# Value projection moved into mid step, masks added after the scores, narrower diagonal tiles

### What is the reference?

```python
c1 = conv_same(elu(x), W1, b1)               # 3x3, 128 -> 128
a, b = split(conv_same(c1, W2, b2), 2)       # 3x3, 128 -> 256
c3 = a * sigmoid(b)
f = c3.reshape(B, 4096, 128)
q, k, v = f @ Wq + bq, f @ Wk + bk, f @ Wv + bv      # widths 4, 4, 16
dot = einsum('bnd,bmd->bnm', q, k) / 4
mask = tril(ones((4096, 4096)), -1)          # strictly below the diagonal
dot = dot - (1.0 - mask) * 1e10
e = exp(dot - max(dot, axis=-1)) * mask
atten = einsum('bnm,bmd->bnd', e / (sum(e) + 1e-10), v)
out = x + c3 + tile(atten, 8) @ W3 + b3
```

### What was edited?

The value projection of chunk s moves from behind the last slot to slot 22 and writes to bB in place of bS; VectorE adds the bias to it there as well. The waits that tied it to the score banks go, and the query projection at slot 23 waits for VectorE's read instead.

The additive masks of diagonal tiles were the first matmul into a bank (start=True), over the whole width for the exponent pairs, with the scores accumulated onto them. Now the scores come first, and the mask is accumulated onto them only over the columns where it isn't all zero. In the second exponent pair of a diagonal block (in all but the first chunk of an image) the first 256 queries, which are masked throughout, are left out of the matmuls, of exp and of the weighted sums.

```diff
+def first_query(g, i):
+    return 2 * P if i == 2 * lc(g) + 1 and lc(g) > 0 else 0
...
-            mask_k = sa("mask_k", [P, CHUNK + 3 * P], BF16)
+            mask_k = sa("mask_k", [P, CHUNK], BF16)
...
             def project(g):
                 pe.wait_ge(S["c3h_ready"], g + 1)
                 pe.wait_ge(S["c3l_ready"], g + 1)
+                pe.wait_ge(S["v_ready"], g + 1)
+                three(psum[:, bB, :], sqh[:, Q_, :], sql[:, Q_, :], c3h[:], c3l[:], True, True)
+                three(psum[:, bC, :], sqh[:, K_, :], sql[:, K_, :], c3h[:], c3l[:], True, True).then_inc(S["qk_mm"], 1)
+
+            def project_values(g):
+                pe.wait_ge(S["c3_ready"], g + 1)
                 if chunk_ok(g - 3):
                     pe.wait_ge(S["o_ready"], g - 2)
-            def project_values(g):
-                if g >= 1:
-                    pe.wait_ge(S["s_drained"], pairs_before(g))
                 for t in range(TILES):
-                    last = mm(psum[:, bS, t * G32:(t + 1) * G32], c3[:, t * P:(t + 1) * P], wv32[:], start=True, stop=True)
+                    last = mm(psum[:, bB, t * G32:(t + 1) * G32], c3[:, t * P:(t + 1) * P], wv32[:], start=True, stop=True)
                 last.then_inc(S["v_mm"], 1)
...
             def max_rows(g):
-                pe.wait_ge(S["v_ready"], min(g + 2, NG))
...
             def score_pair(g, i):
-                              start=not diag, stop=True, skip_group_check=diag)
-                last.then_inc(S["s_filled"], 1)
+                              start=True, stop=True)
+                if not diag:
+                    last.then_inc(S["s_filled"], 1)
...
+            def score_mask(g, i):
                 tp, kc = divmod(i, lc(g) + 1)
                 if kc == lc(g):
                     for a in range(2):
                         t = 2 * tp + a
                         width = 2 * (tp + 1) * P
-                        mm(psum[:, max_bank(g, i) + a, t * P:width], identb[:], mask_q[:, 0:width - t * P], start=True, stop=False, skip_group_check=True)
+                        last = mm(psum[:, max_bank(g, i) + a, t * P:width], identb[:], mask_q[:, 0:width - t * P], start=False, stop=True, skip_group_check=True)
+                    last.then_inc(S["s_filled"], 1)
...
             def exp_free(g, i):
-                if i // 2 == lc(g):
-                    for a in range(2):
-                        o = (TILES - 1 - (2 * (i % 2) + a)) * P
-                        mm(psum[:, exp_bank(g, i) + a, :], identb[:], mask_k[:, o:o + CHUNK], start=True, stop=False)
             def exp_pair(g, i):
-                    last = mm(psum[:, exp_bank(g, i) + a, :], kop[rows_, kslot(key), (t0 + a) * P:(t0 + a + 1) * P], qop[rows_, g % 3, :],
-                              start=kc != lc(g), stop=True)
-                last.then_inc(S["t_filled"], 1)
+                    last = mm(psum[:, exp_bank(g, i) + a, w0:], kop[rows_, kslot(key), (t0 + a) * P:(t0 + a + 1) * P], qop[rows_, g % 3, w0:],
+                              start=True, stop=True)
+                if not diag:
+                    last.then_inc(S["t_filled"], 1)
+
+            def exp_mask(g, i):
+                if i // 2 == lc(g):
+                    t0 = 2 * (i % 2)
+                    w0 = first_query(g, i)
+                    for a in range(2):
+                        end = (t0 + a + 1) * P
+                        last = mm(psum[:, exp_bank(g, i) + a, w0:end], identb[:], mask_k[:, 4 * P - (end - w0):4 * P], start=False, stop=True, skip_group_check=True)
+                    last.then_inc(S["t_filled"], 1)
...
             def attend(g, n):
                 for q in range(4):
-                    last = mm(psum[q * G32:(q + 1) * G32, bP, :], vaug[:, (key % VSLOTS) * TILES + q, :], prob[:, (e + q // 2) % 4, q % 2, :],
-                              start=n == 0, stop=n == lc(g), tile_position=(0, q * G32))
+                    w0 = first_query(g, 2 * n + q // 2)
+                    last = mm(psum[q * G32:(q + 1) * G32, bP, w0:], vaug[:, (key % VSLOTS) * TILES + q, :], prob[:, (e + q // 2) % 4, q % 2, w0:],
+                              start=n == 0, stop=n >= lc(g) - q // 2, tile_position=(0, q * G32), skip_group_check=w0 > 0)
...
                             exp_pair(ce, i)
+                        if score:
+                            score_mask(cm, i)
+                        if exps:
+                            exp_mask(ce, i)
...
+                    if u == 22 and s < NG:
+                        project_values(s)
                     if u == 23 and s < NG:
                         project(s)
-                if s < NG:
-                    project_values(s)
-                elif s < NG + 2:
+                if NG <= s < NG + 2:
                     attention_out(cy)
...
-                a(prob[:, e % 4], psum[:, exp_bank(g, i):exp_bank(g, i) + 2, :], ACT.Exp).then_inc(S["exp_done"], 1)
+                w0 = first_query(g, i)
+                a(prob[:, e % 4, :, w0:], psum[:, exp_bank(g, i):exp_bank(g, i) + 2, w0:], ACT.Exp).then_inc(S["exp_done"], 1)
...
+                        if u == 22:
+                            dve.wait_ge(S["v_mm"], s + 1)
+                            if s >= 3:
+                                dve.wait_ge(S["pv_done"], pairs_before(s - 2) // 2)
+                            src = psum[:, bB, 0:TILES * G32].rearrange("p (t d) -> p t d", d=G32)[:, :, 0:DV]
+                            v0 = (s % VSLOTS) * TILES
+                            tt(vaug[:, v0:v0 + TILES, 0:DV], src, bv_rep[:], ALU.add).then_inc(S["v_ready"], 1)
```

More of the change, by code:

```diff
@@ L438, in project @@
                 pe.wait_ge(S["c3l_ready"], g + 1)
-                if chunk_ok(g - 3):
-                    pe.wait_ge(S["o_ready"], g - 2)
+                pe.wait_ge(S["v_ready"], g + 1)
                 three(psum[:, bB, :], sqh[:, Q_, :], sql[:, Q_, :], c3h[:], c3l[:], True, True)
@@ L444, in project_values @@
             def project_values(g):
-                if g >= 1:
-                    pe.wait_ge(S["s_drained"], pairs_before(g))
+                pe.wait_ge(S["c3_ready"], g + 1)
+                if chunk_ok(g - 3):
+                    pe.wait_ge(S["o_ready"], g - 2)
                 for t in range(TILES):
-                    last = mm(psum[:, bS, t * G32:(t + 1) * G32], c3[:, t * P:(t + 1) * P], wv32[:], start=True, stop=True)
+                    last = mm(psum[:, bB, t * G32:(t + 1) * G32], c3[:, t * P:(t + 1) * P], wv32[:], start=True, stop=True)
                 last.then_inc(S["v_mm"], 1)
@@ L464, in max_rows, with score_free @@
                 last.then_inc(S["m_mm"], 1)
+            def score_free(g, i):
+                if i == 0:
+                    pe.wait_ge(S["q_ready"], g + 1)
+                    pe.wait_ge(S["k_ready"], g + 1)
+                    if g >= 1:
+                        pe.wait_ge(S["mq_ready"], g)
+                elif g == NG - 1:
+                    if i >= 2:
+                        pe.wait_ge(S["s_drained"], pairs_before(g) + i - 1)
+                    else:
+                        pe.wait_ge(S["o_ready"], g - 2)
+                else:
+                    pe.wait_ge(S["s_drained"], pairs_before(g) + i)
             def score_pair(g, i):
@@ L519, in exp_pair @@
                 key = g - lc(g) + kc
+                diag = kc == lc(g)
+                w0 = first_query(g, i)
                 for a in range(2):
                     rows_ = slice((2 + a) * G32, (3 + a) * G32)
-                    last = mm(psum[:, exp_bank(g, i) + a, :], kop[rows_, kslot(key), (t0 + a) * P:(t0 + a + 1) * P], qop[rows_, g % 3, :],
-                              start=kc != lc(g), stop=True)
-                last.then_inc(S["t_filled"], 1)
+                    last = mm(psum[:, exp_bank(g, i) + a, w0:], kop[rows_, kslot(key), (t0 + a) * P:(t0 + a + 1) * P], qop[rows_, g % 3, w0:],
[10 more added lines that the diff above has]
+                    last.then_inc(S["t_filled"], 1)
             def attend(g, n):
-                if n == 0 and g >= 1:
-                    pe.wait_ge(S["att_l"], g)
+                if n == 0:
+                    pe.wait_ge(S["v_ready"], g + 1)
+                    if g >= 1:
+                        pe.wait_ge(S["att_l"], g)
                 e = pairs_before(g) + 2 * n
@@ L1091, in _ @@
                             stt(kop[:, kslot(s), :], psum[:, bC, :], bias[:, KB:KB + 1], tk[:].bitcast(F32), ALU.add, ALU.subtract).then_inc(S["k_ready"], 1)
[L1092 to L1098, removed]
                 if chunk_ok(cy) and s >= NG:
@@ L1294, in _ @@
             link(sel(out=mask_q[:], in_=mask_q[:], compare_op=ALU.is_gt, fill=NEG, base=0, pattern=[[-1, 2 * P]], channel_multiplier=1))
-            link(sel(out=mask_k[:], in_=mask_k[:], compare_op=ALU.is_gt, fill=NEG, base=-3 * P, pattern=[[1, CHUNK + 3 * P]], channel_multiplier=-1))
+            link(sel(out=mask_k[:], in_=mask_k[:], compare_op=ALU.is_gt, fill=NEG, base=-3 * P, pattern=[[1, CHUNK]], channel_multiplier=-1))
```

### What does the profiler show before the change?

The page is one execution under the profiler, slowest core; times in us unless marked ns, Lnnn a source line. Parts: engine busy times, 40 slices in busy tenths (PEclk is TensorE's granted clock), DMA queues, the critical chain, the costliest instruction groups (busy, mean ns, idle before and its releaser), DMA issues.

```text
span 3051.4 us, 33798 instructions
## 1 busy us (share of the span) xinstructions
PE 2738.0 (90%) x13160; PEld 1934.4 (63%) x13192; DVE 1353.4 (44%) x2139; ACT 1249.4 (41%) x2030; POOL 524.8 (17%) x564
## 2 busy tenths in 40 slices
PE   7999999999999999779969989869899789898698
PEld 6655556555655465337747867757677568677577
DVE  3345524553455344533483342563433733335733
ACT  2233333343333423345434444444444444444443
POOL 2100001000100000001061111151111521111611
PEclk9999999999999999969989999979999899999799
DMA  3000000000000000200000010000100000000001
GB/s 83 18 21 21 11 21 21 21 21 21 21 21 8 15 14 15 66 11 1 1 1 1 15 42 1 0 1 1 51 6 1 1 0 15 15 1 1 1 1 28
DMA packets 91004, 46.72 MB, mean 15 GB/s; under 512 B 5088, under 2 KB 90848, under 8 KB 90848
## 3 DMA queue, kind: packets, MB, share of 16 engines
q1 hardware_dynamic: 90848, 44.56, 5.3%
HBM read 27.78 MB, written 16.78 MB: 15 GB/s over the span
## 4 chain that ended last, share of the span: by engine, by line
PE 78%; DVE 11%; ACT 4%; issue 3%; POOL 3%; DMA 0%; DVEq 0%; SPq 0%; ACTq 0%; POOLq 0%
PE psum L383 21%; PE psum L384 19%; PE psum L385 19%; PE psum L534 5%; PE psum L476 4%; DVE mpart L1002 3%; PE psum L699 2%; PE psum L448 1%; DVE pg L1162 1%; PE psum L522 1%; DVE xn L1128 1%; PE psum L514 1%; ACT pg L905 1%; PE psum L390 1%; ACT prob L804 1%
## 5 line engine op out<-in xcount | busy, mean ns | idle before, releaser
L1162 DVE TENSOR_TENSOR pg<-res,pg 128x1024 fp32r<-128x1024 f32 x256 | 313.6, 1225 | 838.9 <-ACT pg L905 838.9
L1002 DVE TENSOR_REDUCE mpart<-psum 128x2 f32<-128x1024 f32 (+1 forms) x288 | 335.9, 1167 | 445.0 <-PE psum L476 445.0
L804 ACT ACTIVATE prob<-psum 128x1024 f32<-128x1024 f32 x288 | 293.9, 1024 | 438.9 <-PE psum L522 438.9
L905 ACT ACTIVATE pg<-res 128x1024 fp32r<-128x1024 f32 x256 | 271.5, 1060 | 383.9 <-PE psum L385 382.7
L383 PE MATMUL psum<-pg,t_planes 128*128 128x512 f32 x1024 | 414.4, 405 | 10.4 <-issue 10.4
L384 PE MATMUL psum<-pg,t_planes 128*128 128x512 f32 x1024 | 407.4, 398 | 0.0
L385 PE MATMUL psum<-pg,t_planes 128*128 128x512 f32 x1024 | 407.4, 398 | 0.0
L383 PE MATMUL psum<-xn_planes 128*128 128x512 f32 x640 | 264.7, 414 | 74.5 <-POOL xn_planes L1333 46.0
L896 ACT ACTIVATE res<-psum 128x1024 f32<-128x1024 f32 x192 | 196.6, 1024 | 231.1 <-PE psum L385 231.1
L383 PE MATMUL psum<-planes,w2h 128*128 128x512 f32 x576 | 270.9, 470 | 4.5 <-DVE planes L979 4.5
L1345 POOL COPY kept<-res 128x512 f32<-128x512 f32 x192 | 118.2, 635 | 819.2 <-ACT res L896 819.2
(11 more groups left out here) (220 smaller groups left out, 4236.8 us busy)
## 6 DMA issues: line engine op xcount, KB each, us to landing
xin<-in_x SPq DMA_DIRECT2D x32, 256.0 KB, 3.2
obuf<-in_x SPq DMA_DIRECT2D x32, 256.0 KB, 2.8
after_layer<-obuf SPq DMA_DIRECT2D x32, 256.0 KB, 2.2
xt_a<-after_layer SPq DMA_DIRECT2D x4, 1024.0 KB, 8.0
xt_b<-after_layer SPq DMA_DIRECT2D x4, 1024.0 KB, 10.1
out_x<-xt_a SPq DMA_DIRECT2D x16, 256.0 KB, 2.9
out_x<-xt_b SPq DMA_DIRECT2D x16, 256.0 KB, 2.9
prob<-in_L_conv_W SPq DMA_DIRECT2D x1, 1152.0 KB, 8.4
```

Source lines behind the costliest of these rows:

```text
L804: a(prob[:, e % 4], psum[:, exp_bank(g, i):exp_bank(g, i) + 2, :], ACT.Exp).then_inc(S["exp_done"], 1)
L905: a(Ph[:, j % 2], pexp[:, j % 2], ACT.Copy).then_inc(S["ph_ready"], 1)
L1002: red(mpart[:, 2 * tp:2 * tp + 2, kc], psum[:, bank:bank + 2, 0:width], AX.X, ALU.max).then_inc(S["s_drained"], 1)
L1162: tt(Pl[:, j % 2], pexp[:, j % 2], Ph[:, j % 2].bitcast(F32), ALU.subtract).then_inc(S["pl_ready"], 1)
```

### How long did it take before?

| what | value |
|---|---|
| median of 3 runs | 3059.09 us (3054.45 to 3061.22) |
| the profiled execution's own time | 3053.26 us |
| its span | 3051.4 us |
| mean granted TensorE clock | 0.939 |
| PE busy | 2738.0 us (90%) |
| DVE busy | 1353.4 us (44%) |
| ACT busy | 1249.4 us (41%) |

### What was expected?

The prediction took TensorE to set the pace where the change acts. It summed +10 us for the move, -14 for the masks and -3 for shorter waits to about -7 us: 3051 us, range 3032 to 3071.

### Faster or slower?

About level: a run takes 0.28% more time than it did.

The changed kernel takes 3066.26 us, the median of 20 runs (3058.64 to 3070.64), against 3057.4 us for the kernel before (20 runs, 3051.41 to 3062.71). The ratio is 1.0028 with a 95% interval of 1.0019 to 1.0036: about 9 us slower, where 3051 us, about 7 us faster, was forecast.

What follows compares the result with a forecast made beforehand.

Steps and rivals of the forecast that it cites:

- the price of the move: Value projection moved from step end to mid step: roughly 10 us lost, net.
- shrink by 0.6 us a step: Tail of each of the 32 steps, from last row maximum to next convolution: about 0.6 us shorter, 18 us in all.
- 6 us of the projection's time in mid step: Of the moved projection's 29 to 38 us in mid step, perhaps 6 fall into waits that exist.
- its mean busy time: Value projection at the step's end, taken as 39.6/32 = 1.24 us each.
- TensorE's idle stretch at the end: Wait at each step's end, for the query write once the projection is gone: from 1.32 to about 1.95 us.
- What mid step costs: Projection issued in mid step: about 0.9 to 1.2 us each, 29 to 38 us.
- 14 us of issue time: Exponent masks, five eighths fewer columns in 28 of 32 chunks: 14 us saved on TensorE.
- 3 us of shorter waits for a row maximum: Score fills in units with exponent masks come about 0.4 us earlier, shortening some waits: 3 us saved.
- the narrower second exponent pair and weighted sums give little: Diagonal blocks: narrower exponent matmuls give almost nothing, as score and exponent matmuls run side by side; weighted sums little too.
- The named risk: Longer idle stretch drops the clock at ten more step ends, 2 us each: 20 us, 3072 us; slower overall had chance 0.28.

### Why was the prediction wrong?

**The main cause.** Moving the value projection into mid step costs about 20 us, and the rest of the change saves about 17. With the move alone the kernel took 3079.55 us against 3059.56 (ratio 1.0069, 1.0049 to 1.0089); with everything but the move it took 3041.9 us (0.9944, 0.9932 to 0.9956). The prediction priced the move at 10 us. Added, the two parts make 1.0013, against 1.0028 measured for the whole; the 0.0015 between them lies within the intervals of the parts, so no extra cost of the combination is shown.

Some 14 of the 20 us remain between executions with the same granted clock (3077.2 us with the move alone, 3063.0 before, both at 0.934 to 0.935). The rest goes with a lower clock: 0.934 in the median with the move alone, 0.937 before on the same chip.

**The step that failed: the price of the move.** The prediction had the stretch between the last row maximum of a step and the next convolution shrink by 0.6 us a step, 18 us in all, and let 6 us of the projection's time in mid step fall into waits. It took the projection's length at the step's end from its mean busy time, 39.6 us over 32 steps, 1.24 us each. Its eight matmul records overlap what follows; from start to start it takes 0.91 us at full clock, and 1.07 us in the mean over all steps, 34.2 us in sum, as some ends run at the lower clock. Most of that was hidden: the next convolution has to wait for VectorE's write of the queries, which VectorE does right after the same last maximum. One step's end at full clock, before and with the change:

```profile
1129.68 0.74 DVE L1089 SCALAR_TENSOR_TENSOR qop<-psum,bias,tq 128x512 fp32r<-128x512 f32 x1
1129.82 1.08 PE L448 MATMUL psum<-wv,c 128*128 128x32 f32 x8 [1.33 <-DVE mpart L1002]
1130.73 0.48 PE L383 MATMUL psum<-planes,w2h 128*128 128x512 f32 x1
```

```profile
1127.28 0.74 DVE L1120 SCALAR_TENSOR_TENSOR qop<-psum,bias,tq 128x512 fp32r<-128x512 f32 x1
1128.17 0.56 PE L388 MATMUL psum<-planes,w2h 128*128 128x512 f32 x1 [2.06 <-DVE qop L1120]
```

From the start of the query write to the next convolution it was 1.05 us at most step ends at full clock, and it is 0.89 us after. Where TensorE was at the lower clock it was up to 1.87 us, and 0.89 after. Summed over 31 step ends in the profiles, 42.0 us became 29.0 with the move alone: 13 us where 18 were forecast, most of them at ends where the clock had fallen. TensorE's idle stretch at the end grew from 1.3 to 2.1 us in return, about as forecast.

Even these 13 us did not show in the time. With the projection's matmuls left out altogether the ratio was 0.9945 (0.9925 to 0.9965), beside 0.9944 with them behind the last slot; the granted clock was 0.928 to 0.932 in three of four executions without them and 0.937 to 0.938 with them.

The Trainium skill ("Trainium Kernel Development and Optimization", Performance Expectations) calls matmul busy time a bad metric for how close a kernel is to roofline, because matmuls are pipelined. This case's rows agree as to the length of an operation: 1.08 us busy beside 0.91 from start to start for one projection in mid step at full clock.

**What mid step costs.** The prediction said 29 to 38 us, less 6 that would fall into waits. The matmuls take 30 us from start to start, summed over the profile of the move alone, 0.91 or 0.81 us each at full clock. Hardly any wait swallowed them: three waits of 0.42 us for a row maximum went away. A second copy of them at slot 22, read and awaited by nobody, cost 1.31% or 40 us, of which 29.4 us are their issue time. The move's counted balance is therefore 30 less 13, 17 us, and the timed one 20.

**The masks: the size was right, one term was not.** The forecast was 14 us of issue time and 3 us of shorter waits for a row maximum. Everything but the move together measured 17.7 us. But the waits were not shorter: between 60 and 1200 us TensorE waited 44.8 us for row maxima before and 46.1 us with everything but the move. So the 3 us came from elsewhere, and that the sum fits is in part luck. That the narrower second exponent pair and weighted sums give little was not tested by itself.

**The last steps and the clock were missing from the sum.** The prediction treated all steps alike and put the clock at nothing. From step 28 to the second layer no first convolution is left to fill the later slots, and the changed kernel's profile has 218.31 us there at a granted clock of 0.70, against 200.87 us at 0.84. The lower level is 1.2 GHz and the upper 2.4. So the time at the lower level, twice (1 - clock) times the length, went from 64 to 131 us. In step 29 of the changed kernel TensorE waited 1.56 us for a maximum and then ran only one score pair and narrow exponent and mask matmuls. From 1193.54 on a weighted sum took 1.94 us in place of 1.06 and the projection 1.92 in place of 1.08, now in the path of the queries, whose matmuls wait 0.41 us more for VectorE to read it:

```profile
1192.73 0.50 PE L495 MATMUL psum<-kop,qop 32*128 32x512 f32 x2 [1.56 <-DVE mpart L1026]
1192.74 0.38 PE L527 MATMUL psum<-qop,kop 32*128 32x256 f32 x2
...
1193.54 1.94 PE L553 MATMUL psum<-prob,vaug 128*32 128x512 f32 x8
...
1195.40 1.92 PE L453 MATMUL psum<-wv,c 128*128 128x32 f32 x8
...
1197.73 0.76 PE L388 MATMUL psum<-c3h,sqh 128*128 128x512 f32 x1 [0.41 <-DVE vaug L1115]
```

With the full width back in the last five chunks the changed kernel's ratio fell from 1.0028 to 0.998 (0.9971 to 0.9988), and its profile had 204.29 us at 0.81 in these steps. With only the mask matmuls wide it was 1.0017 (1.0005 to 1.003), which decides nothing. So it is shown that the width of the last five chunks decides some 15 us in the changed kernel. It is not shown how: the kernel with the move alone is as wide there, and its profile had 216.12 us at 0.73. Which matmuls count, and whether the point in time at which the steps arrive plays a part, stays open.

The Trainium skill ("TensorE: Matmul & The Clock Gate", Part 1) says that "the default state is throttled, and activity releases the throttle". The trace of the full-width kernel agrees in direction, as it does more and ran at the higher clock; that of the move alone, as wide and at 0.73, gives it no support. The same page (Terms) prices throttled time by the share of the clock that is lost, an estimate of 33 us for 67 us more at half clock; the trace has 17.4 us, and TensorE waits for VectorE and ScalarE in part of these steps.

**The named risk.** The prediction's way to a slower kernel was that the longer idle stretch would drop the clock at more step ends, for 3072 us. Up to step 28 the granted clock is 0.96 before and after, and the changed kernel is 2.1 us ahead there. But the narrower masks are in that comparison too. Against the kernel with everything but the move, the time at the lower clock up to step 28 rose from 75 to 82 us with the move, and to 99 us where the projection was left out. Over whole executions the granted clock fell from 0.938 to 0.931 in the median with the move. So the risk was real in kind, though most of the fall came at the end of the layer and not at the step ends that the prediction named. Since the kernel with wide last chunks has the same long idle stretch and a clock of 0.938 to 0.941, the stretch alone does not decide it.

### What carries over to other kernels?

Before an operation is moved out of a wait, ask what else ends that wait: if another engine's work runs beside the operation and is needed by the next one, the operation costs only what it sticks out by, here 0.16 us out of 0.91 at full clock. Moved into a stretch where its engine hardly ever waits, it costs its full start-to-start time. Take such a time from start to start in the timeline, not from busy time over count. Look at the filling and draining steps of a pipeline by themselves, and compare the granted clock of the executions before a difference of some tenths of a per cent is put down to work.

### What was not expected of the hardware?

- Adding work made the kernel faster: full width in five of 32 chunks took the ratio from 1.0028 to 0.998, with the granted clock of the last steps at 0.81 in place of 0.70.
- Taking work away gave nothing: without the projection's matmuls, TensorE was at half clock for 99 us up to step 28, with them for 75 us, summed from the clock records of one profile each; some 10 us saved at the step ends up to step 28 left 1.3 us there.
- The spread of a kernel over its runs changes with its schedule: 3.3 us over 5 runs with everything but the move, 17 us over 12 runs with the wide masks in the last chunks, though more runs make a wider spread by themselves. The time goes with the granted clock: 0.937 to 0.938 in the first, 0.930 to 0.941 in the second.
